# Two layer norms, the router's logits and the store of normalised rows, moved into the tile updates of a third graph aggregation

**Profiler page.** The page is one execution under the profiler, slowest core; times in us unless marked ns, Lnnn a source line. Parts: engine busy times, 40 slices in busy tenths (PEclk is TensorE's granted clock), DMA queues, the critical chain, the costliest instruction groups (busy, mean ns, idle before and its releaser), DMA issues. The chain is left out here.

```text
span 5016.4 us, 77845 instructions
## 1 busy us (share of the span) xinstructions
PE 4032.0 (80%) x13060; PEld 2062.3 (41%) x13061; DVE 2858.8 (57%) x5487; ACT 2093.4 (42%) x5364; POOL 3115.3 (62%) x3451
## 2 busy tenths in 40 slices
PE   3777998877777776888888888888888883689994
PEld 1444444344444443233333333233444331655552
DVE  7999886344444443555666665556566666643234
ACT  1620997444444443444444443444444441112221
POOL 0047775777777775777777775777777772025552
PEclk9666999699999998999999999999999997579997
DMA  2012101333333334777777776777777773401114
GB/s 76 0 41 82 33 0 44 105 120 117 118 119 117 118 117 110 212 219 222 217 219 219 216 219 175 211 217 214 215 216 215 216 216 83 144 31 57 52 54 174
DMA packets 284105, 696.19 MB, mean 139 GB/s; under 512 B 62780, under 2 KB 117242, under 8 KB 283996
## 3 DMA queue, kind: packets, MB, share of 16 engines
q0 software_dynamic: 202592, 593.25, 40.3%
q1 hardware_dynamic: 70896, 90.33, 5.4%
q10 hardware_dynamic: 10508, 11.40, 0.7%
HBM read 629.89 MB, written 65.78 MB: 139 GB/s over the span
## 5 line engine op out<-in xcount | busy, mean ns | idle before, releaser
L1156 POOL DMA_INDIRECT sb_work<-feats,sb_index x2592 | 2458.7, 949 | 901.7 <-issue 745.3
L1177 DVE TENSOR_TENSOR sb_acc<-sb_acc,bank 128x512 f32 (+1 forms) x2592 | 1550.6, 598 | 1473.9 <-PE bank L1217 1064.7
L1217 PE MATMUL bank<-sb_work 128*128 128x512 f32 (+1 forms) x5184 | 2197.2, 559 | 227.9 <-DMA sb_work<-feats,sb_index 188.5
L1217 PEld LDWEIGHTS bank<-sb_work 128*128 128x128 f32 x5184 | 961.4, 201 | 1346.2 <-issue 634.2
L1250 ACT ACTIVATE sb_work<-sb_iota,sb_slot_row 128x128 f32<-128x128 f32 x2592 | 823.6, 388 | 401.2 <-PE bank L1217 395.4
L1239 ACT ACTIVATE sb_index<-sb_slot_dst 128x8 int32 (+1 forms) x324 | 64.3, 200 | 1121.9 <-PE bank L1217 1081.3
L1253 ACT ACTIVATE sb_work<-sb_work,sb_ones 128x512 f32<-128x512 f32 x648 | 467.6, 722 | 21.0
L804 POOL DMA_INDIRECT slots<-sb_work x400 | 386.7, 967 | 129.9 <-issue 117.1
L980 PE MATMUL bank<-sb_wts,sb_stage 128*128 128x512 f32 (+1 forms) x1176 | 462.2, 537 | 2.3 <-ACT sb_stage L949 2.2
L773 PE MATMUL bank<-sb_work 128*128 128x440 f16 x1740 | 337.3, 351 | 35.2 <-DVE sb_work L760 20.7
L980 PEld LDWEIGHTS bank<-sb_wts,sb_stage 128*128 128x128 f32 x1176 | 230.7, 197 | 211.2 <-issue 195.4
(11 more groups left out here) (239 smaller groups left out, 3139.0 us busy)
## 6 DMA issues: line engine op xcount, KB each, us to landing
sb_work<-feats,sb_index POOLq DMA_INDIRECT x2592, 3.6
feats<-sb_acc SPq DMA_DIRECT2D x98, 256.0 KB, 2.3
sb_work<-results SPq DMA_DIRECT2D x6, 1792.0 KB, 16.7
slots<-sb_work POOLq DMA_INDIRECT x400
feats<-sb_acc SPq DMA_DIRECT2D x1, 6272.0 KB, 23.8
sb_stage<-resid SPq DMA_DIRECT2D x49, 128.0 KB, 3.5
sb_acc<-in_x SPq DMA_DIRECT2D x1, 6144.0 KB
sb_stage<-in_x SPq DMA_DIRECT2D x24, 256.0 KB, 3.0
```

Source lines behind the costliest of these rows:

```text
L1156: pool.indirect_dma_start(out=ring[:, s, 0:width], out_offset=None, in_=feats[:, :], in_offset=bass.IndirectOffsetOnAxis(ap=index(p, h)[:, ...
L1177: dve.tensor_tensor(k.acc[:, bass.ds(t, 1), 0:width], k.acc[:, bass.ds(t, 1), 0:width], k.bank[j % BANKS][:, 0:width].rearrange("p (a n) - ...
L1217: pe.matmul(k.bank[j % BANKS][:, 0:width], hot[:, j, :], ring[:, j, 0:width], start=True, stop=True).then_inc(s_sum, 1)
```

**Old kernel.**

- median of 3 runs: 5016.47 us (5013.92 to 5021.91)
- the profiled execution's own time: 5018.29 us
- its span in the trace: 5016.4 us
- granted TensorE clock, mean: 0.902
- busy, share of the span: PE 80%, DVE 57%, ACT 42%, POOL 62%

**Task.**

```python
xn = layernorm(x)
x = x + gnn(xn, edge_index) + mix(xn)          # gnn: three graph convolutions, then a product with Wfc
x = x + ffn(layernorm(x))

def layernorm(x):                              # eps = 1e-5
    return (x - mean(x)) / sqrt(var(x) + eps)

def gnn(x):                                    # row, col, norm from the edges and the nodes' degrees
    h = relu(segment_sum((x @ W1)[col] * norm, row) + b1)
    h = relu(segment_sum((h @ W2)[col] * norm, row) + b2)
    h = relu(segment_sum((h @ W3)[col] * norm, row) + b3)
    return h @ Wfc + bfc

def ffn(x):                                    # 8 experts, the best 2 for each node
    xn = (x - mean(x)) * rsqrt(var(x) + eps) * gamma + beta
    logits = xn @ Wr + br
    top_vals, top_idx = top_k(logits, 2)
    w = softmax(top_vals)
    return sum over e of w[e] * (gelu(xn @ W1[e] + b1[e]) @ W2[e] + b2[e])
```

**Change tried.** The blocks for the two norms and the logits are gone. In the third aggregation each tile's update is followed by a norm (mean and variance by `bn_aggr`, one scaling for both norms together, with eps adapted), by the store of the normalised rows, and, a step later, by two transposes, gamma and beta, and the product for the logits. The experts' first weights load within the aggregation, their second ones in `choose`; `choose` finds the two best experts for all tiles at once; the experts apply gamma and beta to the rows that they gather.

```diff
+    def statistics(self, dve, t, part):        # Update, third layer
+        if part == 0:
+            dve.wait_ge(self.s_done, t + 1)
+            dve.bn_stats(k.stats[:, 0, :], one).then_inc(k.s_norm, 1)
+        else:
+            dve.wait_ge(k.s_norm, 3 * t + 1)
+            reuse(dve, k.s_row, t, 1)
+            dve.bn_aggr(k.spread, k.stats[:, 0, :]).then_inc(k.s_norm, 1)
+    def deviation(self, act, t):
+        act.wait_ge(k.s_norm, 3 * t + 2)
+        act.activation(k.rstd[:, bass.ds(t, 1)], k.spread[:, 1:2],
+                       ACT.Sqrt, bias=k.eps[:, 1:2], scale=1.0 + EPS).then_inc(k.s_root, 1)
+    def invert(self, dve, t):
+        dve.wait_ge(k.s_root, t + 1)
+        dve.reciprocal(k.mean[:, bass.ds(t, 1)], k.rstd[:, bass.ds(t, 1)]).then_inc(k.s_norm, 1)
+    def normalise(self, dve, t, s):
+        if not isinstance(t, int) or t >= 1:
+            dve.wait_ge(self.s_stored, 16 * t)
+        self.reuse(dve, k.s_turned, t)
+        dve.wait_ge(k.s_norm, 3 * t + 3)
+        dve.tensor_scalar(self.rows[s], one, k.spread[:, 0:1], k.mean[:, bass.ds(t, 1)], ALU.subtract, ALU.mult
+                          ).then_inc(k.s_row, 1)
+    def score(self, dve, t, s):
+        dve.wait_ge(k.s_logit, t + 1)
+        dve.tensor_tensor(one, self.B[s][:, 0:EXPERTS], k.br[:, :], ALU.add).then_inc(k.s_scored, 1)
+    def keep_rows(self, act, t, s):
+        self.reuse(act, k.s_logit, t)
+        act.wait_ge(k.s_turned, t + 1)
+        for c in range(KD):
+            ins = act.activation(self.vT[s][:, c * P:(c + 1) * P], self.A[s][:, c * P:(c + 1) * P], ACT.Identity,
+                                 scale=k.gamma[:, c:c + 1], bias=k.beta[:, c:c + 1])
+        ins.then_inc(k.s_kept, 1)
+    def turn_rows(self, pe, t, s):             # two transposes
+        pe.wait_ge(self.k.s_row, t + 1)
+        self.reuse(pe, self.k.s_kept, t)
...
+    def logit(self, pe, t, s):                 # two matmuls with k.Wr, 8 columns
+        pe.wait_ge(self.k.s_kept, t + 1)
+        self.reuse(pe, self.k.s_scored, t)
...
+    def store_rows(self, sp, t, s):
+        sp.wait_ge(self.k.s_row, t + 1)
+        sp.dma_start(self.k.y_rows[bass.ds(t * P, P), :], self.rows[s]).then_inc(self.s_stored, 16)
+def expert_weights(k, sp, a):
+    first = a["L0_ffn_W1"].rearrange("e (c p) n -> p (e c) n", p=P)
+    for q in range(4):
+        for h in range(2):
+            sp.dma_start(k.acc[:, 8 * q + h:8 * q + 8:2, D:2 * D],
+                         first[:, 4 * q:4 * q + 4, h * D:(h + 1) * D]).then_inc(k.s_first, 16)
 def aggregate(k, a, layer, width):
+    if layer == 2:
+        pe_after = {5: u.turn_rows, 11: u.logit}
+        dve_does.update({11: lambda dve, t, s: u.statistics(dve, t, 0), 12: lambda dve, t, s: u.statistics(dve, t, 1),
+                         14: lambda dve, t, s: u.invert(dve, t), 15: u.normalise})
+        dve_after = {13: u.score}
+    def behind(does, j, eng, tile):
+        if tile is not None and j in does and (not isinstance(tile, int) or tile > 0):
+            does[j](eng, tile - 1, 0)
...
+                elif part == 3 and layer == 2:
+                    if not isinstance(t, int) or t > 0:
+                        u.keep_rows(act, t - 1, 0)
+                    u.deviation(act, t)
...
+                    def rows(t):
+                        u.fetch(sp, t, 0)
+                        u.store_rows(sp, t - 1, 0)
                     u.fetch(sp, 0, 0)
-                    with sp.Fori(1, TILES) as t:
-                        u.fetch(sp, t, 0)
+                    with sp.Fori(1, 34) as t:
+                        rows(t)
+                    expert_weights(k, sp, a)
+                    with sp.Fori(34, TILES) as t:
+                        rows(t)
+                    u.store_rows(sp, TILES - 1, 0)
                     sp.wait_ge(u.s_res[0], 16 * TILES)
+                    sp.wait_ge(u.s_stored, 16 * TILES)
...
 def choose(k, a):
-            first = a["L0_ffn_W1"].rearrange("e (c p) n -> p (e c) n", p=P)
...
+            sp.dma_start(k.eW2, a["L0_ffn_W2"].rearrange("e (c p) n -> p (e c) n", p=P)).then_inc(s_w, 16)
...
-            for t in range(TILES):
-                dve.max(best[:, t, :], k.logits[:, t, :]).then_inc(s_best, 1)
...
-            for t in range(TILES):
-                dve.max_index(which[:, t, :], best[:, t, :], k.logits[:, t, :]).then_inc(s_best, 1)
...
+            def top_one(of, best, to):
+                link(dve.tensor_reduce(best, of, AX.X, ALU.max))
+                link(dve.tensor_tensor(to, of, row(best), ALU.is_equal))
+                link(dve.tensor_tensor(to, to, weights, ALU.mult))
+                link(dve.tensor_reduce(first, to, AX.X, ALU.max))
+                link(dve.tensor_tensor(to, to, row(first), ALU.is_equal))
+            top_one(k.logits, top[0], one)
+            link(dve.scalar_tensor_tensor(out=other, in0=one, scalar=-3e38, in1=k.logits, op0=ALU.mult, op1=ALU.add))
+            top_one(other, top[1], two)
...
 def experts(k):
-                dve.tensor_copy(yT[s], B_y[:, 0:D]).then_inc(s_k1, 1)
+                for c in range(KD):
+                    part = slice(c * P, (c + 1) * P)
+                    ins = dve.tensor_scalar(yT[s][:, part], B_y[:, part], k.gamma[:, c:c + 1], k.beta[:, c:c + 1],
+                                            ALU.mult, ALU.add)
+                ins.then_inc(s_k1, 1)
...
 def build(nc, a):
-            update(k, layer)
-        norm(k, "norm2", 0, D)
-        norm(k, "norm3", D, D)
-        logits(k, a)
+            update(k, a, layer)
         choose(k, a)
```

More of the change, by code:

```diff
@@ L120, in allocate @@
     k.mixing = sb("mixing", [P, 512])
+    k.s_norm, k.s_row, k.s_turned, k.s_kept, k.s_logit, k.s_scored, k.s_root, k.s_first = (sem(f"score_{x}") for x in (
+        "normalised", "rows", "turned", "kept", "product", "scored", "deviation", "expert_W1_loaded"))
+    k.spread = k.small[:, 0, 0:2]
+    k.logits = k.bias[0][:, 0:TILES * EXPERTS].rearrange("p (t e) -> p t e", e=EXPERTS)
     k.W1 = k.wts[:, 0:KD * H].rearrange("p (k n) -> p k n", k=KD)
@@ L183, in _ @@
             get(k.Wr[:, :, :], a["L0_ffn_Wr"].rearrange("(k p) n -> p k n", p=P))
-            act.wait_ge(s_w, 16 * (3 + len(rows)))
+            for to, name in ((k.gamma, "L0_ffn_gamma"), (k.beta, "L0_ffn_beta")):
+                for c in range(KD):
+                    get(to[:, c:c + 1], a[name][c * P:(c + 1) * P].rearrange("(p n) -> p n", n=1))
+            act.wait_ge(s_w, 16 * (7 + len(rows)))
         @block.gpsimd
@@ L901, in __init__ @@
         self.s_res = sems[11:13]
+        self.rows = [k.wts[:, i * D:(i + 1) * D] for i in range(depth)]
     def reuse(self, eng, sem, t):
@@ new lines, in score @@
+    def score(self, dve, t, s):
+        k = self.k
+        one = k.logits[:, bass.ds(t, 1), :].rearrange("p a e -> p (a e)")
+        dve.wait_ge(k.s_logit, t + 1)
+        dve.tensor_tensor(one, self.B[s][:, 0:EXPERTS], k.br[:, :], ALU.add).then_inc(k.s_scored, 1)
+    def keep_rows(self, act, t, s):
+        k = self.k
+        self.reuse(act, k.s_logit, t)
[4 more added lines that the diff above has]
+        ins.then_inc(k.s_kept, 1)
@@ new lines, in turn_rows @@
+    def turn_rows(self, pe, t, s):
+        pe.wait_ge(self.k.s_row, t + 1)
+        self.reuse(pe, self.k.s_kept, t)
+        for c in range(KD):
+            mm = pe.transpose(self.A[s][:, c * P:(c + 1) * P], self.rows[s][:, c * P:(c + 1) * P], self.k.ident[:, :])
+        mm.then_inc(self.k.s_turned, 1)
+    def logit(self, pe, t, s):
+        pe.wait_ge(self.k.s_kept, t + 1)
+        self.reuse(pe, self.k.s_scored, t)
+        for c in range(KD):
+            mm = pe.matmul(self.B[s][:, 0:EXPERTS], self.vT[s][:, c * P:(c + 1) * P], self.k.Wr[:, c, :],
+                           start=c == 0, stop=c == KD - 1)
+        mm.then_inc(self.k.s_logit, 1)
@@ L1007, in evenly, with update @@
     return eng.value_load(k.even[0:1, 0:1], min_val=0, max_val=1)
-def update(k, layer):
+def expert_weights(k, sp, a):
[4 more added lines that the diff above has]
+                         first[:, 4 * q:4 * q + 4, h * D:(h + 1) * D]).then_inc(k.s_first, 16)
+def update(k, a, layer):
     u = Update(k, layer, 2, k.work, k.bank)
@@ L1030, in step @@
                     u.finish(dve, t, s)
+                    if layer == 2:
+                        for part in range(2):
+                            u.statistics(dve, t, part)
+                        u.invert(dve, t)
+                        u.normalise(dve, t, s)
+                        u.score(dve, t, s)
                 over_tiles(dve, step)
+                if layer == 2:
+                    dve.wait_ge(k.s_scored, TILES)
                 dve.wait_ge(u.s_done, TILES)
@@ L1042, in step @@
                     u.keep(act, t, s)
+                    if layer == 2:
+                        u.deviation(act, t)
+                        u.keep_rows(act, t, s)
                 over_tiles(act, step)
@@ L1051, in _ @@
                     u.lift(pe, 0, 0)
-                else:
```

(81 more changed lines are left out.)

49 lines of the change are left out of this document (26 added, 23 removed).

**Forecast.** The prediction took GpSimd's gathers to pace the third aggregation, with VectorE and ScalarE having room and TensorE tight. Sum: 5016.5 - 140.5 + 7 + 10 - 7.5 = 4885.5; predicted 4885 us, 8 times in 10 between 4862 and 4920.

**After the run.** New time over old: 0.9753, so faster.

The changed kernel takes 4893.35 us in the median of 4 runs (4891.33 to 4894.5), the kernel before, run beside it, 5018.68 us (5013.92 to 5021.91): a ratio of 0.9753, with a 95% interval of 0.974 to 0.9766. The profiled execution took 4894.5 us, its span is 4892.8 us.

A forecast was written before the change was run, and what follows sets the result against it.

The forecast's parts named there:

- Stages removed: Behind the third aggregation: two norms and the logits vanish as stages of their own, their work entering 49 updates, -140.5 us.
- GpSimd keeps the pace: Third aggregation: GpSimd's gathers still set the 20 us step; TensorE takes one more microsecond in its waits and half-filled stretches.
- The other side that the prediction named: Third aggregation: in-order waits push TensorE 3 us past the 20 us step, 49 times; kernel near 5032 us; slower given 0.02.
- The load of the 4 MB of first expert weights: Within the third aggregation, on the queue that also fetches residuals, with DMA 0.72 busy: charged +10 us.
- The last tile's tail: Behind the final update: the last tile's norm, turn and logits, eight more dependent operations, +7 us.
- The choice of the two experts: Before TensorE's first product in the choice: a 16.5 us wait becomes 9 us with fifteen operations, -7.5 us.

**Why the prediction was right, and where its sum was wrong.**

The main cause of the measured gain, 125.3 us (5018.68 to 4893.35): 140.5 us of norms and logits, which ran as stages of their own while GpSimd stood still and TensorE was busy for 60.76 us of them, are gone as stages, and their work runs on engines that had room in the third aggregation. The two traces account for it: the aggregation and what follows it up to the choice of experts took 23.6 us more, the stages 140.5 us less, which makes 116.9 of the 123.6 us between the two spans. Fewer operations alone do not explain it: the kernel before with its two norms made one took 4976.47 us against 5015.81, 39 us less.

Point by point, with the forecast first:

- Stages removed, -140.5 us: as forecast, read from the two lines at their ends.
- "GpSimd keeps the pace", that is, the third aggregation does not grow by the work put into its steps, because its gathers and not TensorE set a step's length: failed. In 800 us TensorE's idle time in front of its sums fell from 18.9 to 0.0 us, and first to last gather grew from 1083.8 to 1098.2 us. The prediction compared busy times with the length of a step, and named TensorE's clock nowhere. TensorE, in order, waits for relu once in each step (2.0 us on average before, 2.5 after), and right behind that wait its clock is often at half. Before the change a step had room for that: one execution with such a stretch in 22 of the 47 steps that update a tile took 1083.8 us, another with 30 took 1084.1. The added TensorE work, 0.9 us a step, took the room: three executions with the same code for the update had 35, 25 and 19 such steps and took 1098.2, 1092.7 and 1088.7 us, about 0.6 us for each. With the update's transposes moved from behind the third to behind the sixth group, so that sums fill the wait, one such step was left, the stretch took 1082.4 us, and the kernel 4879.76 us. With the router's transposes, product and their companions left out (logits not computed) the stretch took 1085.1 us, though 22 such steps were left. So the added TensorE work and the low clock cost the 14 us together; either one alone left the pace at about that of before. Whether the wait by itself brings the clock down, and why executions of equal code differ in how often it falls, was not isolated. Doing the added transposes twice, 0.38 us more a step, did not lengthen the stretch (1095.6 us): its longest steps grew by 0.2 us, and it had 26 such steps instead of 35.
- The other side that the prediction named, new in-order waits that push TensorE past the step by 3 us, 49 times, did not come: in the 800 us TensorE waited 0.0 us in front of the added transposes and of the logits' products, and the step grew by 0.3 us on average.
- The load of the 4 MB of first expert weights, now within the aggregation, +10 us: wrong term, and near the real loss only by chance. The 4 MB passed beside the gathers at up to 369 GB/s in all. With the load moved back to the choice the kernel took 4886.64 us, 0.9746 of before against 0.9753, with overlapping intervals, and its aggregation differed mostly in a part where no load ran. The load was not free for the gathers: they took 6.1 us to land in the median from 3890 to 3930 us, and 3.6 in the 110 us behind. In the changed kernel TensorE came later than they did. With the update's transposes moved, where GpSimd sets the pace again, TensorE waited 2.81 us for one gather, and two later steps were longer by some 0.8 us together; that is what the term is worth there, an estimate from the starts of the gathers. The 10 us were taken from stores that waited behind another load in one queue; the gathers have a queue of their own (q0 in the profile, the load is on q1). The Trainium skill, page "DMA: Bandwidth & Descriptors", section "SWDGE vs HWDGE vs iDMA", says that each DMA engine takes turns between the queues of software and hardware descriptors; the trace agrees in so far as both queues moved at once: from 3890 to 3930 us q0 moved 8.08 MB (202 GB/s) and q1 4.71 MB, and in the 110 us behind q0 moved 22.69 MB (206 GB/s).
- The last tile's tail (its norm, transposes and logits behind the final update), +7 us: it became 9.2, from the last gather to the next stage. Of these 7.7 lie behind the final update, which is what the term was for (from the last residual to the next stage 13.2 us instead of 5.5). This term was near.
- The choice of the two experts, shortened because it is done for all tiles at once, -7.5 us: it became -2.9. The first VectorE chain did shrink as forecast, from 16.5 us, which TensorE waited for its first product, to 8.7 (4225.61 to 4234.3 us). But the exponential stands on ScalarE behind the issue of sixteen loads, which ends at 4236.84 us; before, VectorE waited 1.04 us for it, now it waits 4.09 us. With the loads issued by SyncE the choice took 80.8 us instead of 84.6.
- 3.3 us of the gain lie ahead of the third aggregation, where nothing of weight was changed; runs with equal code there began their third aggregation between 3096.6 and 3099.6 us.

The forecast gain was 131 us, that of the medians was 125.3 and that of the two spans 123.6. Between forecast and spans, the aggregation's loss was 4.4 us larger than what was charged for the load, the tail cost 2.2 us more and the choice 4.6, against 3.3 us gained ahead of it and 0.4 behind. The mechanism of the gain was right; that the sum came so near is in part luck, because 10 us charged for the load stood where TensorE cost 14.4.

**What to carry to other kernels.**

Work that runs as a stage between barriers is worth moving under a stage paced by another engine, and its length is a good first estimate of the gain. But an engine's room there is not the step less its busy time: an in-order wait counts too, and TensorE may come out of such a wait at half clock, which costs nothing while the step has room for it and shows once added work has taken that room. So place an operation that waits on another engine as late as the step allows. When a chain is made shorter, look at what ran beside it: an operation that was hidden, here for the most part an exponential behind sixteen DMA issues, can be the next wait. And count in the trace what varies between executions of equal code before a difference of a few us is put down to an edit.

**What the runs showed of the hardware.**

TensorE's granted clock fell to 0.50, that is to 1.2 of 2.4 GHz, for about 3 us at a time in a stage where it was busy for 105 of 120 us, right behind waits of about 2.5 us; in the kernel before the clock was 0.94 from 3380 to 3500 us as well. With those waits filled it stayed at 1.00 in two of the three stretches shown and was 0.97 in the third, where it fell at the end of a wait of 2.81 us for a gather. How often it falls varies between executions of equal code (in 35, 25 and 19 of 47 steps), and the stage's length with it (1098.2, 1092.7 and 1088.7 us). Without the added work that made no difference (22 and 30 steps, 1083.8 and 1084.1 us). And 4 MB at up to 369 GB/s in all went through beside gathers in a stage that kept the DMA engines busy for 0.72 of the time; the gathers then took 6.1 us to land instead of 3.6, at nearly the same rate.
